# Four layers on one core: another order of VectorE's and ScalarE's work, other queues for small moves, another ranking loop, and halves instead of quarters in a residual

## The chip, the cores and the metric

The kernel runs on 1 core of one Trainium2 chip. The metric is the time of one execution on the device in microseconds (us). One core has TensorE (PE), VectorE (DVE), ScalarE (ACT), GpSimd (POOL) and SyncE (SP), each with its own stream of instructions, and 16 DMA engines. The engines meet through semaphores: an instruction can raise one, and another engine's stream stands still until it has reached a value. SP and ACT also issue the DMA transfers, each in its own stream.

## The reference

Input: `x`, 8 images of 128 channels and 64 x 64 pixels in f32. Four layers follow, each of the form `x = x + layer(group_norm(x))`. Two of them are touched.

Layer 1, per pixel and over a 3 x 3 neighbourhood with reflected edges:

```python
counts = 1 + round(dn * 7)            # from a Laplacian of the channel mean, scaled per image
cn  = xc / norm(xc);  pn = patches / norm(patches)
sim = einsum('bcp,bckp->bkp', cn, pn)              # 9 cosines per pixel
order = argsort(-sim, axis=1)
wts = exp(top_sim) * (arange(9) < kvals);  wts /= sum(wts)
out = einsum('bckp,bkp->bcp', pat_sorted, wts)
enhanced = out + group_norm(x)
return enhanced + w2 @ relu(w1 @ enhanced + b1) + b2
```

Layer 3 sweeps a convolution of 9 taps over the image, down, up, to the right and to the left: each row (then each column) is `row + relu(conv1d(row before))`. The layer's input is added to the result at the end.

## The kernel before

The layers run one after another, with barriers between them; the intermediate results lie in DRAM. The order of work within a layer is written out by hand, one stream for each engine.

**Layer 1.** The 8 images are taken in 4 pairs, `t` = 0 to 3. A pair is cut into 8 blocks of 8 rows (`STEPS`), `c` = 0 to 7. In round `t` two things run at once: the blocks of pair `t` are prepared (their similarities), and the blocks of pair `t - 1` are finished with the weights of the round before. Round 0 only prepares, round 4 only finishes. Between rounds DVE runs `weights(t)`, which needs all blocks of pair `t`, and all engines wait for it.

Preparing block `c` is a chain over the engines: ACT normalizes it (`norm`, L1518), PE transposes it (`turn`, L1431), ACT copies it out of PSUM into `xt` (`copy_turned`, L1530), SP sends it shifted by a column to `xleft` and `xright` in 8 transfers (`shift`, L1303 to L1306). Then five products are made: two on DVE (`side_prods`, L1674 and L1675), two on POOL (`prod_up` L1383, `prod_right` L1389) and the square on ACT (`square`, L1553). DVE sums them over the channels: `side_sums` (L1685, L1681) and `pool_sums` (L1681, three sums, of which the first reads ACT's square). The last raises `summed`, at which the buffers of the products are free. DVE, ACT's `square` and POOL handle block `c - 1` in step `c`.

Finishing block `c`: DVE makes diagonal matrices from the weights (`build`, L1641), one for each of 10 source rows `s` = 0 to 9, with 1, 2, 3, 3, 3, 3, 3, 3, 2, 1 target rows. PE multiplies with them (`gather`, L1456). PE's stream in a step is: `affine` (L1443), gather 0 and 1, `hidden` of image 0 of the block before (L1466), `turn`, gather 2 to 4, `down` of image 0 (L1472), `hidden` of image 1, gather 5 and 6, `down` of image 1, gather 7 to 9. ACT applies `relu` (L1538) to what `hidden` gives and copies out what `down` gives (`copy_ffn`, L1546). POOL then adds twice for each image (`result`, L1397 and L1399), and DVE takes statistics (`stats`, L1659). In each step POOL has the two images of `result` first and then its two products.

`weights(t)`: after the last sums DVE computes inverse norms and raises `cols_ready`, at which SP issues 12 small transfers between partitions (L1362). ACT issues 12 others, of `dots` (L1619), as soon as the sums and its square root are done. DVE waits for all 24 (`cols_shifted`). Then it ranks the nine similarities: for each distance `d` = 1 to 8 three instructions over `9 - d` rows of 64 elements (L1747 to L1749), each waiting for the one before it (`link`).

**Layer 3.** All images lie in SBUF in `state`, in two halves of four images which take turns: while PE convolves the carry of one half (27 matmuls, L2296), DVE adds the other's (L2374) and splits the new carry in two parts (L2359, L2361). Each half's sweep is one step after another; half 1 lags by `LEAD` = 5 steps and so does the last 5 steps of the kernel alone. Meanwhile the layer's input is loaded again and added to columns that the last sweep has passed: columns 32 to 63 by POOL (L2338), 16 to 31 by POOL (L2344), 0 to 15 by DVE (L2397, `add_left`, one image after each of the last steps and four more at the end). ACT issues these loads; the buffer `xres` holds four halves or eight quarters of an image. SP stores each image in two parts of 1 MB when its three additions are done (L2263).

## Time and profile before

| | |
|---|---|
| median of 3 runs | 6150.13 us (6149.94 to 6157.13) |
| the profiled execution's own time | 6150.13 us |
| its span in the profile | 6148.3 us |
| busy in the span: PE, DVE, ACT, POOL | 83%, 67%, 39%, 38% |
| layer 0, 1, 2, 3 (first to last instruction) | 57 to 2557, 2564 to 3571, 3578 to 4424, 4430 to 6148 us |
| layer 1: the four waits of all engines for `weights` | at 2702, 2920, 3140 and 3361 us |

The profile is one execution. Its span counts from the first to the last instruction; the device's time is 1.8 us longer. A busy share is an average over layers that have different limits, so each place that the change touches is read by itself: the timeline of one step, the waits, and the stretches by window. Times in the timeline are counted from the start of the span.

### The profile page before, as it was taken

How to read it: one execution, taken by the hardware profiler on the slowest of the kernel's cores; microseconds unless marked ns; L12 is line 12 of the kernel's file. 1: busy time of each engine (PE TensorE's matmuls, PEld its weight loads, DVE VectorE, ACT ScalarE, POOL GpSimd, SP SyncE). 2: the span in 40 equal slices, each digit the busy share in tenths (PEclk: the TensorE clock that was granted, in tenths of full speed). 3: DMA queues.
4: the chain of work that ended last, by engine and by line, in shares of the span. 5: the costliest groups of instructions: out<-in, count | busy, mean ns of one | idle time of the engine just before them, and what ended most of it. 6: DMA issues, size and time to landing. Idle time of an engine off the chain costs nothing. (4 is left out here: it accounts for less than half of the span.)

```text
span 6148.3 us, 127922 instructions
## 1 busy us (share of the span) xinstructions
PE 5110.6 (83%) x49134; PEld 4074.9 (66%) x49134; DVE 4136.1 (67%) x7276; ACT 2408.4 (39%) x4304; POOL 2325.3 (38%) x1356
## 2 busy tenths in 40 slices
PE   2878787878787878528667859999899999999997
PEld 1656565656565656315445547777699999999987
DVE  5777676767676767669879569999633333455565
ACT  1656565656565656414334245656300000000000
POOL 1535353535353535326435258888500000000021
PEclk9989898989898989759889979999899999999999
DMA  3000000000000000124333210101220000000056
GB/s 140 16 29 16 29 16 29 16 29 16 29 16 29 16 29 16 46 91 143 120 104 122 74 45 37 49 34 49 93 80 0 0 0 0 0 0 0 0 55 137
DMA packets 290007, 268.75 MB, mean 44 GB/s; under 512 B 223392, under 2 KB 224672, under 8 KB 282400
## 3 DMA queue, kind: packets, MB, share of 16 engines
q1 hardware_dynamic: 90304, 245.71, 11.4%
q10 hardware_dynamic: 199264, 17.17, 2.7%
q8 instruction: 277, 4.54, 0.3%
q14 instruction: 162, 1.33, 0.1%
HBM read 156.27 MB, written 67.11 MB: 36 GB/s over the span
## 5 line engine op out<-in xcount | busy, mean ns | idle before, releaser
L2374 DVE SCALAR_TENSOR_TENSOR l_state<-l_conv,l_state 128x256 f32 (+1 forms) x500 | 292.3, 585 | 782.9 <-PE l_conv L2296 782.9
L527 POOL TENSOR_TENSOR l_probs<-l_probs,l_inv 128x1024 f32<-128x1024 f32 x256 | 493.0, 1931 | 565.5 <-DVE l_inv L937 564.9
L2296 PE MATMUL l_conv<-l_carry_hi,l_taps_hi 128*128 128x248 f32 (+2 forms) x4500 | 626.5, 284 | 36.0 <-DVE l_carry_hi L2359 36.0
L2296 PE MATMUL l_conv<-l_carry_lo,l_taps_hi 128*128 128x248 f32 (+2 forms) x4500 | 620.3, 282 | 6.7 <-DVE l_carry_lo L2361 6.7
L2296 PE MATMUL l_conv<-l_carry_hi,l_taps_lo 128*128 128x248 f32 (+2 forms) x4500 | 625.9, 284 | 0.0
L2296 PEld LDWEIGHTS l_conv<-l_carry_hi,l_taps_hi 128*128 128x128 f32 x4500 | 578.0, 190 | 40.0 <-DVE l_carry_hi L2359 39.6
L2338 POOL TENSOR_TENSOR l_state<-l_state,l_xres 128x2048 f32<-128x2048 f32 x8 | 37.1, 4669 | 1478.1 <-DVE l_carry_lo L2361 1478.1
L2147 DVE SCALAR_TENSOR_TENSOR l_acc<-l_xpad,l_w,l_acc 128x1024 f32<-128x1024 f32 x448 | 574.5, 1289 | 14.8 <-ACT l_acc L2048 1.3
L1967 POOL TENSOR_TENSOR l_sum<-l_sum,l_prod 128x1024 f32<-128x1024 f32 x224 | 539.0, 2406 | 111.4 <-ACT l_prod L2064 93.0
L2296 PEld LDWEIGHTS l_conv<-l_carry_hi,l_taps_lo 128*128 128x128 f32 x4500 | 579.1, 190 | 0.0
L2296 PEld LDWEIGHTS l_conv<-l_carry_lo,l_taps_hi 128*128 128x128 f32 x4500 | 573.7, 189 | 8.0 <-DVE l_carry_lo L2361 8.0
L606 PEld LDWEIGHTS l_upper<-l_rows_T,l_hats 128*64 128x64 f32 x16384 | 516.6, 142 | 86.4 <-issue 84.7
L606 PE MATMUL l_upper<-l_rows_T,l_hats 128*64 128x64 f32 x16384 | 551.8, 228 | 0.0
L773 ACT ACTIVATE l_probs<-l_probs,l_shift 128x256 f32<-128x256 f32 x1024 | 507.4, 498 | 103.3 <-DVE l_shift L922 101.6
L590 PE MATMUL l_lower<-l_hats,l_rpe 32*128 32x256 f32 x4096 | 315.2, 423 | 262.5 <-issue 119.9
L517 POOL TENSOR_TENSOR l_hats<-l_table,l_place 128x1024 f32<-128x1024 f32 x256 | 499.2, 1950 | 0.0
L898 DVE TENSOR_SCALAR l_hats<-l_hats 128x1280 f32<-128x1280 f32 x256 | 374.0, 1461 | 169.1 <-ACT l_hats L751 169.0
L513 POOL TENSOR_TENSOR l_hats<-l_table,l_place 128x256 f32<-128x256 f32 x256 | 180.8, 706 | 765.5 <-PE l_upper L606 392.8
L922 DVE CUSTOM_DVE_ANT_0 l_probs<-l_lower,l_bias 128x256 f32<-128x256 f32 x1024 | 370.0, 418 | 58.9 <-PE l_lower L621 45.2
L590 PEld LDWEIGHTS l_lower<-l_hats,l_rpe 32*128 32x128 f32 x4096 | 203.6, 196 | 309.6 <-issue 222.8
L634 PEld LDWEIGHTS l_upper<-all_ident,l_probs 128*128 128x128 f32 x2048 | 258.0, 158 | 196.8 <-issue 124.9
L621 PE MATMUL l_lower<-l_keys,l_q 32*128 32x256 f32 x2048 | 341.4, 463 | 31.0 <-ACT l_bias L764 15.6
(295 smaller groups left out, 9467.8 us busy)
## 6 DMA issues: line engine op xcount, KB each, us to landing
l_xleft<-l_xt SPq DMA_DIRECT2D x64, 283.5 KB
l_xright<-l_xt SPq DMA_DIRECT2D x64, 283.5 KB
stat_xs<-in_x SPq DMA_DIRECT2D x8, 2048.0 KB, 23.0
l_hats<-in_x SPq DMA_DIRECT2D x8, 2048.0 KB, 7.9
l_xraw<-in_x SPq DMA_DIRECT2D x8, 2048.0 KB, 8.6
after_layer<-l_xraw SPq DMA_DIRECT2D x64, 256.0 KB, 2.0
l_xblk<-after_layer SPq DMA_DIRECT2D x32, 512.0 KB, 5.1
l_xsum<-after_layer SPq DMA_DIRECT2D x32, 512.0 KB, 5.6
```

What stands on the lines that cost most here:

```text
L517: pool.tensor_tensor(xhat(ky).rearrange("c (n i) -> c n i", i=W), grid.rearrange("c (n i) -> c n i", n=1).to_broadcast([C, KW, W]), place[ ...
L527: pool.tensor_tensor(part, part, inv[:, u, cols].rearrange("c (j o) -> c j o", o=1).to_broadcast([C, 4, KEYS]), ALU.mult).then_inc(scaled_ ...
L590: last = pe.matmul(bank[r][:, h * YHAT:(h + 1) * YHAT], rpe[rows, ky // 2, GROUP_HEADS * g + h, :], yhat(ky)[rows, :], start=True, stop=True)
L606: last = pe.matmul(bank[4 + half][64 * s:64 * s + 64, n * UNITS:(n + 1) * UNITS], xhat(ky)[:, k * W:(k + 1) * W], rows_T[:, ky % 2, k, 64 ...
L621: last = pe.matmul(bank[2 * half + h][:, k * KEYS:(k + 1) * KEYS], q[rows, i * C:(i + 1) * C], keys[rows, :], start=True, stop=True)
L773: act.activation(probs[:, u, m, :], probs[:, u, m, :], ACT.Exp, scale=-1.0, bias=shift[:, u, m:m + 1], accum_out=sums[:, u, m:m + 1]).then ...
L898: dve.tensor_scalar(slot, slot, 1.0, 0.0, ALU.subtract, ALU.min).then_inc(hats_ready, 1)
L922: last = dve.tensor_tensor_reduce(probs[:, u, m, :], bank[m // 2][:, (m % 2) * KEYS:(m % 2 + 1) * KEYS], bias[:, unit(o, m), :], 1.0, 3.0e ...
L1967: pool.tensor_tensor(part33(blk), part33(blk), rows(prod33[:, j % PRODUCTS, :]), ALU.add).then_inc(added33, 1)
L2147: last = dve.scalar_tensor_tensor(acc, src, tap, acc, op0=ALU.mult, op1=ALU.add)
L2296: last = pe.matmul(conv[h][:, 0:HB * W].rearrange("c (b w) -> c b w", b=HB)[:, :, lo:lo + ncol], w[:, s, k, :], carry[:, h, :, at:at + nco ...
L2374: dve.scalar_tensor_tensor(row, conv[h][:, 0:HB * W].rearrange("c (b w) -> c b w", b=HB), 0.0, row, op0=ALU.max, op1=ALU.add).then_inc(lin ...
```

## The change

Layer 1, four edits. (1) The 12 transfers of `dots` are issued by SP, mixed with its own 12 and after `cols_ready`, and no longer by ACT. (2) ACT's `square` of block `c - 1` moves from behind `enhance` to behind `relu(g, 1)`, just ahead of the last `copy_ffn`. (3) DVE's order in a step changes: sums come between other groups of `build`, and `pool_sums` comes ahead of `build` 7 to 9. (4) The ranking goes row by row instead of distance by distance, with a sum over the rows and a subtraction of one row.

Layer 3, one edit. (5) The residual is added in two halves: the right one by POOL as before, the left one (columns 0 to 31) by DVE in two parts of 32 rows each. POOL's additions of a quarter go. The left halves of images 4 to 7 use the same four buffers as those of images 0 to 3, so each of these loads waits for the additions of an earlier image.

```diff
--- before.py
+++ after.py
@@ -1357,8 +1357,18 @@
                             (inv_avg[lo, 1, 2, 1:H + 1], inv_avg[hi, 1, 1, 1:H + 1]),
                             (inv_avg[first, 0, 0, 1:H + 1], inv_avg[second, 0, 1, 1:H + 1]),
                             (inv_avg[last, 0, 2, 1:H + 1], inv_avg[but1, 0, 1, 1:H + 1]),
+
+                            (dots[hi, 3, :], dots[lo, 5, :]),
+                            (dots[first, 3, :], dots[first, 5, :]),
                         ]
-                        for to, of in moves:
+
+                        more = [
+                            (dots[lo, 8, 0:H - 1], dots[hi, 0, 1:H]),
+                            (dots[last, 8, 0:H - 1], dots[but1, 2, 1:H]),
+                            (dots[hi, 6, 0:H - 1], dots[lo, 2, 1:H]),
+                            (dots[first, 6, 0:H - 1], dots[second, 0, 1:H]),
+                        ]
+                        for to, of in moves + more:
                             sp.dma_start(to, of).then_inc(cols_shifted, 16)
 
                     sp.wait_ge(weights_ready, t + 1)
@@ -1581,8 +1591,6 @@
                         put_stage(t, c, u)
                     if before:
                         enhance(*block_before(t, c, 1), 1 - u)
-                    if t < PAIRS and not (isinstance(c, int) and c == 0):
-                        square(t, c - 1)
                     if t < PAIRS:
                         norm(t, c, u)
                     if before:
@@ -1592,6 +1600,8 @@
                     if before:
                         copy_ffn(g, 1 - u, 0)
                         relu(g, 1)
+                    if t < PAIRS and not (isinstance(c, int) and c == 0):
+                        square(t, c - 1)
                     if before:
                         copy_ffn(g, 1 - u, 1)
                 steps(act, t, step)
@@ -1602,21 +1612,6 @@
                     act.activation(xt[:, t % 2, H + 1, :], xt[:, t % 2, H - 1, :], ACT.Copy)
                     act.wait_ge(norm_sums, t + 1)
                     act.activation(total[:, :], dots[:, 4, :], ACT.Sqrt).then_inc(roots, 1)
-                    act.wait_ge(summed, (t + 1) * STEPS)
-                    for b in range(2):
-                        p = 64 * b
-                        lo, hi = slice(p, p + 63), slice(p + 1, p + 64)
-                        first, second, but1, last = (slice(p + q, p + q + 1) for q in (0, 1, 62, 63))
-                        moves = [
-                            (dots[hi, 3, :], dots[lo, 5, :]),
-                            (dots[first, 3, :], dots[first, 5, :]),
-                            (dots[lo, 8, 0:H - 1], dots[hi, 0, 1:H]),
-                            (dots[last, 8, 0:H - 1], dots[but1, 2, 1:H]),
-                            (dots[hi, 6, 0:H - 1], dots[lo, 2, 1:H]),
-                            (dots[first, 6, 0:H - 1], dots[second, 0, 1:H]),
-                        ]
-                        for to, of in moves:
-                            act.dma_start(to, of).then_inc(cols_shifted, 16)
                     act.wait_ge(sims_ready, t + 1)
                     act.activation(wins[:, :, :], sim[:, :, :], ACT.Exp).then_inc(exps_ready, 1)
             g = PAIRS * STEPS - 1
@@ -1742,11 +1737,12 @@
                 for k in range(K2):
                     last = dve.memset(rank[:, k, :], float(K2 - 1 - k))
                 link(last)
-                for d in range(1, K2):
-                    m = K2 - d
-                    link(dve.tensor_tensor(beats[:, 0:m, :], sim[:, 0:m, :], sim[:, d:K2, :], ALU.is_ge))
-                    link(dve.tensor_tensor(rank[:, d:K2, :], rank[:, d:K2, :], beats[:, 0:m, :], ALU.add))
-                    link(dve.tensor_tensor(rank[:, 0:m, :], rank[:, 0:m, :], beats[:, 0:m, :], ALU.subtract))
+                for j in range(K2 - 1):
+                    m = K2 - 1 - j
+                    link(dve.tensor_tensor(beats[:, 0:m, :], sim[:, j:j + 1, :].to_broadcast([C, m, H]), sim[:, j + 1:K2, :], ALU.is_ge))
+                    dve.tensor_tensor(rank[:, j + 1:K2, :], rank[:, j + 1:K2, :], beats[:, 0:m, :], ALU.add)
+                    link(dve.reduce_sum(total[:, :], beats[:, 0:m, :].rearrange("p k y -> p y k"), axis=LX))
+                    link(dve.tensor_tensor(rank[:, j, :], rank[:, j, :], total[:, :], ALU.subtract))
 
                 link(dve.tensor_tensor(rank[:, :, :], rank[:, :, :], kval[:, :].rearrange("p (o y) -> p o y", o=1).to_broadcast([C, K2, H]), ALU.is_lt))
                 link(dve.tensor_tensor(wins[:, :, :], wins[:, :, :], rank[:, :, :], ALU.mult))
@@ -1780,17 +1776,19 @@
                 def step(c, u):
                     lagging = t < PAIRS and not (isinstance(c, int) and c == 0)
                     if t >= 1:
-                        build(t, c, 0, 1, 2, 3, 4)
+                        build(t, c, 0, 1, 2)
                     if lagging:
                         side_prods(t, c - 1, 1 - u)
                     if t >= 1:
-                        build(t, c, 5, 6)
+                        build(t, c, 3, 4)
                     if lagging:
                         side_sums(t, c - 1)
                     if t >= 1:
-                        build(t, c, 7, 8, 9)
+                        build(t, c, 5, 6)
                     if lagging:
                         pool_sums(t, c - 1)
+                    if t >= 1:
+                        build(t, c, 7, 8, 9)
                     if second_before(t, c):
                         stats(*block_before(t, c, 2), u)
                 steps(dve, t, step)
@@ -2200,11 +2198,10 @@
         taps_lo = mem.sbuf("taps_lo", [C, 4, K, C], FP32R)
         carry_hi = mem.sbuf("carry_hi", [C, HALVES, HB, EDGE + W + EDGE], FP32R)
         carry_lo = mem.sbuf("carry_lo", [C, HALVES, HB, EDGE + W + EDGE], FP32R)
-        SLOTS, MID, QUARTER = 4, W // 2, W // 4
-        xres = mem.sbuf("xres", [C, SLOTS * H * MID])
-        wraws = [xres[:, s * C * K:(s + 1) * C * K].rearrange("c (i k) -> c i k", k=K) for s in range(4)]
-        halves = [xres[:, s * H * MID:(s + 1) * H * MID].rearrange("c (h w) -> c h w", w=MID) for s in range(SLOTS)]
-        quarters = [xres[:, b * H * QUARTER:(b + 1) * H * QUARTER].rearrange("c (h w) -> c h w", w=QUARTER) for b in range(B)]
+        SLOTS, MID = 4, W // 2
+        xres = mem.sbuf("xres", [C, SLOTS, H, MID])
+        wraws = [xres[:, :, :, :].rearrange("c s h w -> c (s h w)")[:, s * C * K:(s + 1) * C * K].rearrange("c (i k) -> c i k", k=K)
+                 for s in range(4)]
         conv = [mem.psum(f"conv{h}", [C, CHUNK]) for h in range(HALVES)]
         wt_ps = [mem.psum(f"wt{h}", [C, CHUNK]) for h in range(2)]
 
@@ -2219,10 +2216,8 @@
         taps_hi_ready = mem.sem("taps_hi_ready")
         edges_zero = mem.sem("edges_zero")
         waits_met = mem.sem("waits_met")
-        half_loaded = [mem.sem(f"half_loaded{k}") for k in range(SLOTS)]
-        quarter_loaded = [mem.sem(f"quarter_loaded{b}") for b in range(B)]
+        res_loaded = [mem.sem(f"res_loaded{k}") for k in range(SLOTS)]
         right_added = mem.sem("right_added")
-        middle_added = mem.sem("middle_added")
         left_added = mem.sem("left_added")
         stored = mem.sem("stored")
 
@@ -2243,9 +2238,9 @@
                     yield LEAD, [(1, s, STEPS[s] - LEAD), (0, s + 1, 0)]
             yield LEAD, [(1, 3, STEPS[3] - LEAD)]
 
-        def residual(b, lo, hi):
-
-            return x_in[b].rearrange("c (h w) -> c h w", w=W)[:, :, lo:hi]
+        def residual(p):
+
+            return x_in[p % B].rearrange("c (h w) -> c h w", w=W)[:, :, MID * (p < B):MID * (p < B) + MID]
 
         block = ctx.enter_context(nc.Block())
 
@@ -2258,8 +2253,7 @@
             for b in range(B):
                 for part in range(2):
                     sp.wait_ge(right_added, b + 1)
-                    sp.wait_ge(middle_added, b + 1)
-                    sp.wait_ge(left_added, b + 1)
+                    sp.wait_ge(left_added, 2 * b + part + 1)
                     sp.dma_start(out[b][:, part * (HW // 2):(part + 1) * (HW // 2)],
                                  state[:, b, part * (H // 2):(part + 1) * (H // 2), :].rearrange("c h w -> c (h w)")).then_inc(stored, 16)
             sp.wait_ge(stored, 32 * B)
@@ -2318,30 +2312,21 @@
                 act.wait_ge(x_loaded[b], 16)
                 last = act.activation(flat_b, flat_b, ACT.Identity, scale=sh.rstd[:, b:b + 1], bias=sh.shift[:, b:b + 1])
             last.then_inc(line_ready[1], 1)
-            for b in range(B):
-                wait(act, right_added, b + 1 - SLOTS)
-                act.dma_start(halves[b % SLOTS], residual(b, MID, W)).then_inc(half_loaded[b % SLOTS], 16)
-            for b in range(B):
-                act.wait_ge(right_added, b // 2 + SLOTS + 1)
-                act.dma_start(quarters[b], residual(b, QUARTER, MID)).then_inc(quarter_loaded[b], 16)
-            for b in range(B):
-                act.wait_ge(middle_added, b + 1)
-                act.dma_start(quarters[b], residual(b, 0, QUARTER)).then_inc(quarter_loaded[b], 16)
+            for p in range(2 * B):
+                if SLOTS <= p < B + SLOTS:
+                    act.wait_ge(right_added, p + 1 - SLOTS)
+                elif p >= B + SLOTS:
+                    act.wait_ge(left_added, 2 * (p + 1 - SLOTS - B))
+                act.dma_start(xres[:, p % SLOTS, :, :], residual(p)).then_inc(res_loaded[p % SLOTS], 16)
 
         @block.gpsimd
         def _(pool):
             for b in range(B):
 
                 pool.wait_ge(lo_ready[b // HB], BEFORE[3] + (W - 2 - MID) + 2)
-                pool.wait_ge(half_loaded[b % SLOTS], 16 * (b // SLOTS + 1))
-                right = state[:, b, :, MID:W]
-                pool.tensor_tensor(right, right, halves[b % SLOTS], ALU.add).then_inc(right_added, 1)
-            for b in range(B):
-
-                pool.wait_ge(lo_ready[b // HB], BEFORE[3] + (W - 2 - QUARTER) + 2)
-                pool.wait_ge(quarter_loaded[b], 16)
-                middle = state[:, b, :, QUARTER:MID]
-                pool.tensor_tensor(middle, middle, quarters[b], ALU.add).then_inc(middle_added, 1)
+                pool.wait_ge(res_loaded[b % SLOTS], 16 * (b // SLOTS + 1))
+                half = state[:, b, :, MID:W]
+                pool.tensor_tensor(half, half, xres[:, b % SLOTS, :, :], ALU.add).then_inc(right_added, 1)
 
         @block.vector
         def _(dve):
@@ -2390,11 +2375,13 @@
             last.then_inc(line_ready[0], 1)
             part(0, 0, 0, 1)
 
-            def add_left(b):
-
-                dve.wait_ge(quarter_loaded[b], 32)
-                left = state[:, b, :, 0:QUARTER]
-                dve.tensor_tensor(left, left, quarters[b], ALU.add).then_inc(left_added, 1)
+            def add_left(*pieces):
+
+                for q in pieces:
+                    b, r = q // 2, q % 2 * (H // 2)
+                    dve.wait_ge(res_loaded[b % SLOTS], 16 * ((B + b) // SLOTS + 1))
+                    half = state[:, b, r:r + H // 2, 0:MID]
+                    dve.tensor_tensor(half, half, xres[:, b % SLOTS, r:r + H // 2, :], ALU.add).then_inc(left_added, 1)
 
             for steps, parts in stretches():
                 if parts[0] == (1, 3, STEPS[3] - LEAD) and len(parts) == 1:
@@ -2402,7 +2389,7 @@
                     for q in range(LEAD):
                         step(1, 3, STEPS[3] - LEAD + q)
                         if q < HB:
-                            add_left(q)
+                            add_left(2 * q, 2 * q + 1)
                     continue
                 if parts[0] == (1, 0, 0):
                     part(1, 0, 0, 1)
@@ -2414,8 +2401,7 @@
                     for h, s, first in parts:
                         step(h, s, i + first)
             dve.wait_ge(lo_ready[1], BEFORE[3] + STEPS[3] + 1)
-            for b in range(HB, B):
-                add_left(b)
+            add_left(*range(2 * HB, 2 * B))
 
 def program(nc, x, table, w, out):
 
```

## Rows read from the trace of the kernel before

**Rows 1.** The head of the page

```profile
span 6148.3 us, 127922 instructions
```

**Rows 2.** A round of layer 1 by window: length, busy time (instructions) by engine

```profile
2960.00:3140.00 180.00, 159.69 (x1184) 104.69 (x1184) 163.48 (x167) 78.23 (x111) 102.06 (x48) 0.96 0.46 147
```

**Rows 3.** Timeline of one step of layer 1: start, length, engine, line [idle before]

```profile
3067.08 1.98 PE L1443 MATMUL l_gather_ps<-l_xsum,l_gdiag 128*128 128x512 f32 x4
...
3076.68 1.48 DVE L1641 TENSOR_TENSOR l_wdiag<-l_diag,l_wsrc 128x576 f32<-128x576 f32 x3
...
3078.08 3.46 DVE L1681 TENSOR_REDUCE l_dots<-l_prod 128x1024 f32 x3
...
3081.26 0.69 ACT L1538 ACTIVATE l_hid<-l_hid_ps,l_b 128x512 f32<-128x512 f32 x1 [0.17 <-PE l_hid_ps L1466]
...
3085.22 2.39 PEld L1456 LDWEIGHTS l_gather_ps<-l_wdiag,l_stage 64*128 64x128 f32 x36 [0.76 <-DVE l_wdiag L1641]
...
3086.09 2.01 POOL L1397 TENSOR_TENSOR l_res<-l_res,l_enh 128x512 f32<-128x512 f32 x1 [3.02 <-ACT l_res L1546]
...
3087.68 1.98 PE L1443 MATMUL l_gather_ps<-l_xsum,l_gdiag 128*128 128x512 f32 x4
```

**Rows 4.** Timelines of other steps, DVE and POOL in each other's way

```profile
3024.28 6.43 POOL L1397 TENSOR_TENSOR l_res<-l_res,l_enh 128x512 f32<-128x512 f32 x1 [3.02 <-ACT l_res L1546]
...
3068.72 4.65 DVE L1641 TENSOR_TENSOR l_wdiag<-l_diag,l_wsrc 128x576 f32<-128x576 f32 x2
...
3069.89 2.86 POOL L1383 TENSOR_TENSOR l_prod<-l_xt 128x1024 f32 x1
```

**Rows 5.** Timeline at the end of round 1

```profile
2887.16 1.98 PE L1443 MATMUL l_gather_ps<-l_xsum,l_gdiag 128*128 128x512 f32 x4
...
2906.47 3.42 DVE L1674 TENSOR_TENSOR l_prod<-l_xt,l_xleft 128x1024 f32<-128x1024 f32 x1 [3.65 <-issue]
...
2918.89 0.20 DVE L1695 COPY l_dots<-l_dots 128x63 f32<-128x63 f32 x1
```

**Rows 6.** Waits of round 0: us in total, times, longest

```profile
DVE l_prod L1674 <- DMA l_xright<-l_xt: 37.2, 4, 19.8
```

**Rows 7.** Timeline of two steps of round 0

```profile
2610.41 0.60 ACT L1530 ACTIVATE l_xt<-l_turn_ps 128x512 f32 x1 [1.38 <-PE l_turn_ps L1431]
...
2621.99 1.22 DVE L1674 TENSOR_TENSOR l_prod<-l_xt,l_xleft 128x1024 f32<-128x1024 f32 x1 [6.27 <-DMA l_xright<-l_xt]
...
2633.47 1.06 ACT L1553 ACTIVATE l_prod<-l_xt 128x1024 f32 x1 [11.13 <-DVE l_dots L1681]
```

**Rows 8.** Timeline of the weights of round 0

```profile
2701.43 9.52 ACTq L1619 DMA_DIRECT2D l_dots<-l_dots  x12
...
2702.82 9.15 SPq L1362 DMA_DIRECT2D l_inv_avg<-l_inv_avg  x12
...
2719.97 0.69 DVE L1747 TENSOR_TENSOR l_beats<-l_sim 128x512 f32<-128x512 f32 x1
...
2731.79 0.76 DVE L1751 TENSOR_TENSOR l_rank_or_wout<-l_rank_or_wout,l_kval 128x576 f32<-128x576 f32 x1
...
2734.00 0.99 DVE L1754 TENSOR_REDUCE l_total<-l_wins 128x64 f32<-128x576 f32 x1
```

**Rows 9.** Layer 3: the first loads of half images, and timeline of a last step

```profile
4477.10 16.63 ACTq L2323 DMA_DIRECT2D l_xres<-after_layer  x4
...
6108.20 0.70 DVE L2374 SCALAR_TENSOR_TENSOR l_state<-l_conv,l_state 128x256 f32<-128x256 f32 x1 [1.80 <-PE l_conv L2296]
...
6110.05 1.21 DVE L2397 TENSOR_TENSOR l_state<-l_state,l_xres 128x1024 f32<-128x1024 f32 x1
```

**Rows 10.** Layer 3 by window; the last three columns: clock, DMA share, GB/s

```profile
4490.00:4500.00 10.00, 10.00 (x86) 10.00 (x85) 3.71 (x11) 0.00 (x0) 0.00 (x0) 1.00 1.29 203
...
6000.00:6060.00 60.00, 58.56 (x478) 57.52 (x478) 43.31 (x54) 0.00 (x0) 20.30 (x8) 1.00 0.93 70
...
6110.00:6115.00 5.00, 3.62 (x30) 3.42 (x29) 2.99 (x6) 0.00 (x0) 0.00 (x0) 1.00 0.99 419
```

## The prediction

> **What bounds the kernel now.** I read the page's head for the span [rows 1], then only the places that the change touches, since layers 0 and 2 are left alone: a round of layer 1 by window [rows 2], the timeline of one of its steps [rows 3], timelines in which VectorE and GpSimd meet [rows 4], the end of a round [rows 5], the waits and timeline of round 0 [rows 6, 7], the weights [rows 8], and layer 3 [rows 9, 10].
>
> In rounds 1 to 3 of layer 1 a step of PE (from `affine` to `affine`) takes 87.68 - 67.08 = 20.60 us [rows 3]. PE is busy for 159.69 / 8 = 19.96 us of it, DVE for 163.48 / 8 = 20.4 us [rows 2]: both are nearly full, but DVE runs ahead. It has built the matrices 7 to 9 by 78.16, and PE takes them at 85.22, 7.1 us later [rows 3]. In round 0 three of the blocks wait for the shifted rows, and in the weights all stand still but DVE and the two queues. At the kernel's end the DMA engines are full with stores (0.99, 419 GB/s) [rows 10].
>
> **Square and sums, rounds 1 to 3.** I count from P, the start of `affine`. The second `relu(g, 1)` ends at 81.26 + 0.69 = P + 14.9 [rows 3]. In the new stream of ACT the square follows it and lasts 1.06 us [rows 7]: P + 15.9. The first of the three `pool_sums` reads it, so DVE waits there, and the sums end 3.4 us later, P + 19.3. Only behind them stands `build` 7 to 9, which PE wanted at 85.22, P + 18.1. The lead of DVE is gone, and each step becomes one ring: hidden, relu, square, sums, build, gather, next step. What is queued behind DVE's wait is the builds, and PE waits for them. Everything else of the new order has slack: `build` 3 to 6 is still done before PE asks for it, and the last `copy_ffn` starts at P + 18.2 in any case.
>
> With undisturbed builds (0.7, 0.5 and 0.3 us, 1.48 together [rows 3]) the last is ready at P + 20.8, its gather takes 0.75 us, a step is 21.6 to 22.9 us. But POOL's additions begin at 86.09, P + 19.0, just ahead of `build` 7. An addition of POOL and a DVE instruction with two inputs from SBUF run one after the other: two builds took 4.65 us around POOL's 2.86 [rows 4]; three take 1.48 where POOL is elsewhere [rows 3]. In [rows 4] DVE was held up first and then POOL's next instruction came in between each time. So I lay them in turn: POOL's first addition to 20.2, build 7 to 20.85, POOL's second (1.15) to 22.0, build 8 to 22.45, POOL's next product (2.2) to 24.65, build 9 to 24.9. Gather 9 adds 0.75 and the hand-over 0.1: P + 25.75. A step costs 25.75 - 20.6 = +5.15 us. The other bound is a DVE that keeps the pair once it has it: in [rows 4] an addition of POOL had to wait until 6.43 us had passed while DVE ran a row of them. Then only the first addition lies ahead (build 9 at 22.3), a step of 23.1, +2.5 us. I take 5.15, since the held-up build is that of the 4.65 us row.
>
> The Trainium skill ("SBUF - State Buffer", section "SBUF: two separate sides") says that this port pair is an exclusive lock which whoever starts first holds for the whole instruction. That gives the 5.15 when each instruction releases it; the 6.43 us row shows that a stream of DVE can hold it longer, which gives 2.5.
>
> Steps 1 to 6 of a round carry the full price: 6 x 5.15 = 30.9. In step 1 the products of block 0 come late and `build` 3 and 4 now stand behind them: 0.9, by laying the new order over its times. The end of a round: before, the last products start at 2906.47 - 2887.16 = P + 19.3 and the sums are done at 2918.89, P + 31.7 [rows 5]. Now DVE is through step 7 at P + 22.0, POOL's last two products fall on it (a 1024-element instruction then takes 3.4 us [rows 5]), and the sums end at about P + 34.2: +2.5. A round: 34.3. Three rounds: **+102.9** (54 to 114).
>
> **Round 0.** There ACT's square waits for the sums of the block before (11.13 us in the row shown) and holds up the next block's `norm`, so `turn_copied` at 2611.0 lets the products start only at 2621.99 [rows 7]. With the square behind `copy_turned`, the next block is turned a step earlier and its shift starts with `summed`, 10 to 11 us ahead of its products, while DVE's own sums take 11.4. DVE's waits for shifted rows, 37.2 us in 4 with the first of 19.8 that stays, lose 37.2 - 19.8 = 17.4 [rows 6]: **-17** (-10 to -17.4).
>
> **Weights, the transfers.** Both queues issued 12 at once: ACT 9.52 us from 2701.43, SP 9.15 us from 2702.82 [rows 8], all but at the same time, and DVE waits for the last. Now SP issues 24 after `cols_ready`: 12 x 0.75 = 9.0 us more on the path, with nothing to hide them, in four rounds **+36** (24 if the single rows go faster, 38 at most).
>
> Here a rule of the Trainium skill speaks for the move ("DMA: Bandwidth & Descriptors", section "Issuing engines are not separate DMA queues"): issuing from several engines saves only the sequencer's time, usually small beside the transfer. By "usually small" the move would cost next to nothing and the sum would lose 36 us. In the rows the sequencer's time is the large part, 0.75 us for each of 24 transfers of at most 16 KB.
>
> **Weights, the ranking.** Before: 24 linked instructions from 2719.97 to 2731.79, 11.82 us [rows 8], a third (3.94) for each kind. Now, for the same sizes: comparisons 3.94; additions 3.94 less 8 x 0.11, as nothing waits for them; sums over the rows, which are strided: 0.99 where a plain instruction of the same 576 elements takes 0.76 [rows 8], so 3.94 plus between 0.9 (in proportion) and 1.9 (0.24 each); 8 subtractions of 64 elements, 0.26 each, 2.1. Together 14.0 to 14.9, +2.2 to +3.1 per round, **+10.5** in four (8.6 to 12.5).
>
> **Layer 3.** Two parts of 1.21 us instead of one [rows 9] fit in the last steps: DVE sat idle for 1.80 us [rows 9] before its next addition. POOL's quarters go; in the stretch with all eight PE lost only 60 - 58.56 = 1.4 us [rows 10]: **-1.4**. The price is at the end. The left halves of images 4 to 7 need a buffer that images 0 to 3 leave only in the last steps, when the stores already fill the DMA engines. A half has 8192 pieces of 128 bytes; four of them, with nothing else running, moved at 203 GB/s [rows 10] and held ACT's queue 16.63 us [rows 9]: 4.19 MB / 203 = 20.6 us for 4. In full DMA engines this is added to the stores, and behind the last of them come an addition and its store: +1 us. **+21.6**. Bounds: 9.9 us at the stores' 419 GB/s, if the small pieces slip in between, and 28 if they go slower beside the stores.
>
> **The sum** on the profiled execution's own 6150.13: 102.9 - 17 + 36 + 10.5 - 1.4 + 21.6 = 152.6, so 6302.7. That execution is the median of the runs, and I give 6303.
>
> **Rivals.** (A) Undisturbed order of DVE: it keeps the port pair behind POOL's first addition, a step costs 2.5. For it the 6.43 us row, against it the 4.65. 18 steps x 2.65 less: 6255. (B) The new order of the steps costs nothing in rounds 1 to 3, as the 7.1 us lead absorbs it, or as the wait for the square is shorter than I lay it. Against it: lead does not help where the wait repeats in each step. 102.9 less: 6200. (C) The loads at the end or the collisions with POOL cost more than in the rows taken (the last loads starve behind the stores, build 9 and the next round's first builds are held too): 1 to 2 us a step more, 6330 to 6345. (D) Faster: the new order takes DVE out of POOL's way. In a step of [rows 4] DVE lost 3.2 us on two builds, and more on a product. The rest of the change costs 36 + 10.5 + 20.2 - 17 = 50, so it decides from 50 / 21 = 2.4 us saved a step; at 5 us it gives 6150 + 50 - 105 = 6095. Against it: PE has only 20.6 - 19.96 = 0.64 us to give in a step [rows 2].
>
> **Chances.** Forecast 0.50, A 0.22, B 0.10, C 0.12, D 0.03; the rest, 0.03, is a mixture near no change. The range reaches from A with a cheaper end (6255 less 12 for the loads, and some for the transfers) to the beginning of C: 6238 to 6335. A measurement of this kernel can tell a difference of 0.2% (12 us) from none: faster by more 0.03, within it 0.01, slower 0.96.
>
> **What would show it.** In the profile after: a wait of DVE's L1681 for ACT's square of 4 us or so in 21 steps; steps of about 25.7 us from L1443 to L1443, with PE waiting for L1641; builds 7 to 9 with 5 us in the place of 1.5; round 0 without waits of 5 to 6 us for the shifted rows; SP issuing 24 transfers in 18 us in each of the weights and DVE's wait there at 19 us; loads on ACT's queue among the stores, and a DMA share near 1 for 62 us at the end. The prediction fails if a step grows by less than 2 us (then the ring is not closed: the square must be ready before DVE wants it), or if the loads at the end vanish among the stores.

## The result and the profile after

The change makes the kernel slower: 6379.66 us (median of 4 runs, 6375.53 to 6383.16) against 6152.47 (4 runs, 6149.94 to 6157.13), a ratio of 1.0368 with a 95% interval of 1.035 to 1.0386. The forecast of 6303 (6238 to 6335) had the sign and missed the size: its sum of 152.6 us stands against 222.7 us between the two profiled spans.

The head of the page after answers to [rows 1]:

```profile
span 6371.0 us, 127916 instructions
```

Here is where the 222.7 us lie, measured between the same marks in both traces (first copy of `weights`, start of each `affine`, first load of layer 3):

| term | forecast, us | measured, us |
|---|---|---|
| layer 0, whose code is the same | 0 | +2.4 |
| round 0 | -17 | -16.0 |
| six steps of each of rounds 1 to 3 | +95.4 | 525.1 - 371.2 = **+153.9** |
| last step to `weights`, rounds 1 to 3 | +7.5 | 115.7 - 92.8 = **+22.9** |
| transfers, four waits of DVE | +36 | +33.2 |
| ranking, four times | +10.5 | +9.1 |
| layer 3 | +20.2 | 1739.6 - 1718.0 = +21.6 |
| the rest (starts of the rounds above all) | 0 | -4.4 |

Two terms miss by 58.5 and 15.4 us, the others are within 5 us each. So the question is a step of rounds 1 to 3. It was 20.6 us before and I forecast 25.75. Now 15 of the 18 steps take 27.5 or 30.7 us, the other three 26.4 to 28.1, and the mean is 29.2. The timeline of a step of round 3, which answers to [rows 3] (start, length, engine, line, in brackets the idle time before):

```profile
3420.15 3.78 PE L1453 MATMUL l_gather_ps<-l_xsum,l_gdiag 128*128 128x512 f32 x4
...
3437.85 1.46 ACT L1548 ACTIVATE l_hid<-l_hid_ps,l_b 128x512 f32<-128x512 f32 x2
...
3439.21 1.05 ACT L1563 ACTIVATE l_prod<-l_xt 128x1024 f32 x1
...
3440.40 3.47 DVE L1676 TENSOR_REDUCE l_dots<-l_prod 128x1024 f32 x3 [9.89 <-ACT l_prod L1563]
...
3443.45 1.27 POOL L1407 TENSOR_TENSOR l_res<-l_res,l_enh 128x512 f32<-128x512 f32 x1 [3.02 <-ACT l_res L1556]
3443.78 5.52 DVE L1636 TENSOR_TENSOR l_wdiag<-l_diag,l_wsrc 128x576 f32<-128x576 f32 x3
3444.80 1.67 POOL L1409 TENSOR_TENSOR l_res<-l_res,l_xres 128x512 f32<-128x512 f32 x1
3445.39 3.20 PE L1466 MATMUL l_gather_ps<-l_wdiag,l_stage 64*128 64x192 f32 x24 [2.74 <-DVE l_wdiag L1636]
3446.43 2.66 POOL L1393 TENSOR_TENSOR l_prod<-l_xt 128x1024 f32 x1
...
3449.36 1.54 PE L1466 MATMUL l_gather_ps<-l_wdiag,l_stage 64*128 64x64 f32 x12 [0.77 <-DVE l_wdiag L1636]
3450.83 2.07 PE L1453 MATMUL l_gather_ps<-l_xsum,l_gdiag 128*128 128x512 f32 x2
```

The ring is the forecast one, link by link: hidden, relu, square, sums, builds 7 to 9, gather, next step. DVE waits for the square, the builds take 5.52 us because POOL's two additions and its product take turns with them, and PE waits 2.74 and then 0.77 us. What is not as forecast is PE's own part. The four `affine` matmuls take 3.78 us where they took 1.98, and the sums begin at 40.40 - 20.15 = P + 20.25 instead of P + 15.9. The windows say why (length, busy time of PE, PEld, DVE, ACT and POOL; then clock, DMA share, GB/s). The first three lie around the waits of the step before, the next two in the middle of this one, the last covers 220 us of round 2:

```profile
3412.00:3414.00 2.00, 0.00 (x0) 0.00 (x0) 2.00 (x3) 1.86 (x2) 1.23 (x1) 1.00 0.89 255
3414.00:3416.00 2.00, 1.29 (x12) 1.12 (x12) 2.00 (x2) 0.00 (x0) 1.92 (x3) 0.86 0.82 301
3416.00:3418.00 2.00, 1.90 (x16) 1.36 (x12) 2.00 (x2) 0.00 (x0) 2.00 (x1) 0.50 0.52 126
...
3428.00:3430.00 2.00, 2.00 (x6) 0.85 (x6) 2.00 (x4) 0.79 (x2) 0.00 (x0) 0.73 0.00 0
3430.00:3432.00 2.00, 1.13 (x9) 0.72 (x9) 0.50 (x1) 1.12 (x2) 0.00 (x0) 1.00 0.00 0
...
3024.00:3244.00 220.00, 189.97 (x1158) 121.03 (x1158) 150.02 (x148) 76.90 (x110) 76.49 (x43) 0.84 0.36 116
```

PE stood still from 3412 to 3414, still at the full 2.4 GHz; just behind this wait the granted clock is 0.50, 1.2 GHz, and it comes back only at about 3429, nine us into the next step. Over the round the clock is 0.84 where [rows 2] had 0.96. DVE is busy for 150 of 220 us: what was the fuller engine now waits.

Steps of both lengths have the same two waits of PE for the builds, 2.74 and 0.77 us. What differs is how long the clock is down: 7.0 us in a step of 27.5 us, 13.6 us in one of 30.7. Two steps of round 3 that follow each other:

```profile
3361.98:3389.49 27.51, 23.12 (x150) 15.04 (x148) 20.80 (x21) 10.04 (x14) 10.53 (x7) 0.87 0.37 120
3389.49:3420.15 30.66, 26.27 (x151) 16.68 (x149) 20.82 (x21) 10.04 (x14) 10.55 (x7) 0.78 0.34 108
```

The end of round 2, which answers to [rows 5]:

```profile
3218.85 2.93 PE L1453 MATMUL l_gather_ps<-l_xsum,l_gdiag 128*128 128x512 f32 x3
...
3239.05 3.47 DVE L1676 TENSOR_REDUCE l_dots<-l_prod 128x1024 f32 x3 [9.83 <-ACT l_prod L1563]
...
3242.43 5.79 DVE L1636 TENSOR_TENSOR l_wdiag<-l_diag,l_wsrc 128x576 f32<-128x576 f32 x3
3242.67 2.72 POOL L1393 TENSOR_TENSOR l_prod<-l_xt 128x1024 f32<-128x1024 f32 x1 [23.13 <-DVE l_dots L1676]
...
3249.35 1.20 DVE L1669 TENSOR_TENSOR l_prod<-l_xt,l_xleft 128x1024 f32<-128x1024 f32 x1
...
3259.55 0.20 DVE L1690 COPY l_dots<-l_dots 128x63 f32<-128x63 f32 x1
```

In the last step builds 7 to 9 stand ahead of the last products, and POOL's last two products start in the same instant: the builds take 5.79 us. `weights` starts at P + 40.7 where [rows 5] had P + 31.7.

Round 0, against [rows 6]: only the first wait for the shifted rows is left.

```profile
DVE l_prod L1669 <- DMA l_xright<-l_xt: 20.3, 1, 20.3
```

The weights of round 0, against [rows 8]. The first two lines are of the kernel before: the start of `weights`, and the first instruction behind the wait for the shifted columns. The others are of the kernel after:

```profile
2701.20 0.19 DVE L1695 COPY l_dots<-l_dots 128x63 f32<-128x63 f32 x1
...
2713.08 0.15 DVE L1706 COPY l_inv_avg<-l_inv_avg 128x1 f32<-128x1 f32 x1 [10.23 <-DMA l_inv_avg<-l_inv_avg]
```

```profile
2687.59 0.19 DVE L1690 COPY l_dots<-l_dots 128x63 f32<-128x63 f32 x1
...
2707.45 0.15 DVE L1701 COPY l_inv_avg<-l_inv_avg 128x1 f32<-128x1 f32 x1 [18.21 <-DMA l_dots<-l_dots]
...
2714.34 0.69 DVE L1742 TENSOR_TENSOR l_beats<-l_sim 128x512 f32<-128x512 f32 x1
...
2715.68 1.00 DVE L1744 TENSOR_REDUCE l_total<-l_beats 128x64 f32<-128x512 f32 x1
...
2728.45 0.76 DVE L1747 TENSOR_TENSOR l_rank_or_wout<-l_rank_or_wout,l_kval 128x576 f32<-128x576 f32 x1
```

From the start of `weights` to the columns 19.86 us pass (before 11.88), in the ranking 14.11 (before 11.82). Of its instructions only the strided sums cost more than a plain one of their size, 1.00 against 0.69 us for 512 elements (for 192 elements both take 0.36).

Layer 3 at the end, the timeline and then two windows, against [rows 9, 10]:

```profile
6307.78 39.65 ACTq L2320 DMA_DIRECT2D l_xres<-after_layer  x4
...
6363.09 2.36 DVE L2384 TENSOR_TENSOR l_state<-l_state,l_xres 128x1024 f32<-128x1024 f32 x2 [12.26 <-DMA l_xres<-after_layer]
```

```profile
6325.00:6330.00 5.00, 0.00 (x0) 0.00 (x0) 0.05 (x1) 0.00 (x0) 0.00 (x0) 0.70 1.03 424
...
6329.00:6371.00 42.00, 0.00 (x0) 0.00 (x0) 9.45 (x8) 0.00 (x0) 0.00 (x0) 0.50 1.06 303
```

The last four halves are loaded among the stores, each addition waits for its load, and the DMA engines are full (1.06) while they move only 303 GB/s.

### The profile page after: what moved, and what is told of

The parts are those of the page before. It is cut to its first block and busy times, and to the rows that moved or that the text cites. A ratio compares the mean times of both kernels' runs of the same rounds, so it can differ in the third digit from the quotient of the medians.

```text
span 6371.0 us, 127916 instructions
## 1 busy us (share of the span) xinstructions
PE 5211.8 (82%) x49134; PEld 4132.8 (65%) x49134; DVE 4159.3 (65%) x7316; ACT 2407.6 (38%) x4304; POOL 2260.0 (35%) x1348
## 5 line engine op out<-in xcount | busy, mean ns | idle before, releaser
L1466 PEld LDWEIGHTS l_gather_ps<-l_wdiag,l_stage 64*128 64x128 f32 x3840 | 320.8, 217 | 186.6 <-DVE l_wdiag L1636 115.2
L1466 PE MATMUL l_gather_ps<-l_wdiag,l_stage 64*128 64x192 f32 (+2 forms) x3840 | 367.1, 346 | 77.3 <-DVE l_wdiag L1636 77.2
```

The source lines that it names most:

```text
L1466: last = pe.matmul(gather_ps[u][b][:, (s - 2 + first) * W:(s - 1 + final) * W], stage[at, u, s, :], matrices(s)[at, dx, :, :].rearrange("p ...
```

## The experiments

After the result I had one theory: the ring costs 5.15 us a step at full clock, as forecast, and its waits make PE lose the clock, which costs the rest. Its rivals: the taking turns of DVE and POOL costs more than I laid; the moved transfers or the late square alone do it. All kernels below are the changed one with one edit, but the last. The kernel before, run with them, took 6157.26 us (with the first four) and 6158.48 (with the others). This table is worked out from the traces: six steps of rounds 1, 2 and 3, and the way from the last step's start to `weights`.

| kernel | six steps, us | last step to `weights`, us |
|---|---|---|
| before | 123.9, 123.6, 123.7 | 31.7, 30.5, 30.6 |
| after | 175.2, 173.3, 176.6 | 37.5, 40.7, 37.5 |
| square back | 124.7, 123.6, 125.9 | 31.4, 31.0, 32.9 |
| DVE's order back | 136.2, 127.6, 127.7 | 33.1, 33.1, 34.4 |
| PE filled | 156.1, 154.4, 154.5 | 36.5, 36.5, 36.5 |
| POOL behind the builds | 140.1, 141.5, 141.4 | 37.6, 37.6, 37.6 |
| ACT's transfers back | 170.8, 170.7, 170.7 | 40.8, 40.7, 40.7 |
| ranking back | 171.9, 179.7, 166.0 | 40.8, 37.5, 40.8 |
| quarters back | 168.2, 176.6, 176.7 | 40.7, 40.8, 40.8 |

**The square back in its place (e1_square_back).**

```diff
                     if before:
                         enhance(*block_before(t, c, 1), 1 - u)
+                    if t < PAIRS and not (isinstance(c, int) and c == 0):
+                        square(t, c - 1)
                     if t < PAIRS:
                         norm(t, c, u)
...
-                    if t < PAIRS and not (isinstance(c, int) and c == 0):
-                        square(t, c - 1)
```

> The changed kernel (6379.7 us, steps of 27.5 and 30.7 us in rounds 1 to 3) with ACT's square at its old place ahead of norm; DVE's new order stays. Theory (the ring hidden, relu, square, sums, build 7 to 9 makes the steps long, and the clock falls because of it): the ring is open, steps of 20.6 to 21.5 us, the granted clock of rounds 1 to 3 back to 0.94 or more, and round 0 loses its 16 us gain: 6215 to 6240 us. Rival 1 (DVE's new order alone makes the steps long, by its collisions with POOL): steps stay over 24 us, over 6290 us. Rival 2 (late square alone would be harmless): no change beyond round 0, 6395 us.

Measured: 6221.04 us (6218.2 to 6227.25), ratio 1.0106 (1.0089 to 1.0123). Six of its steps by window:

```profile
3010.00:3133.00 123.00, 117.85 (x886) 77.66 (x886) 123.00 (x120) 59.88 (x84) 85.21 (x36) 1.00 0.48 153
```

A step is back at 20.6 us (15 of the 18; the other three take 21.7 or 21.8), though DVE keeps its new order. What is left over the kernel before is 6221.04 - 6157.26 = 63.8 us between the medians and 72.5 us between the profiled spans. In the traces the transfers (33.2), the ranking (9.1) and layer 3 (22.3) make up most of it. Without the late square round 0 gains nothing: it is 4.2 us longer than before.

**DVE's order back, the square left late (e2_order_back).**

```diff
                     if t >= 1:
-                        build(t, c, 0, 1, 2)
+                        build(t, c, 0, 1, 2, 3, 4)
                     if lagging:
                         side_prods(t, c - 1, 1 - u)
                     if t >= 1:
-                        build(t, c, 3, 4)
+                        build(t, c, 5, 6)
                     if lagging:
                         side_sums(t, c - 1)
                     if t >= 1:
-                        build(t, c, 5, 6)
+                        build(t, c, 7, 8, 9)
                     if lagging:
                         pool_sums(t, c - 1)
-                    if t >= 1:
-                        build(t, c, 7, 8, 9)
```

> The changed kernel with DVE's old order of a step (builds 0 to 4, products, builds 5 and 6, side sums, builds 7 to 9, pool sums); the square stays late. Theory (it takes both edits to close the ring, as builds 7 to 9 no longer stand behind the wait for the square): steps of 20.6 to 22 us, round 0 keeps its gain: 6195 to 6235 us. Rival (the late square alone closes a ring through builds 0 to 4 of the next step): steps of 24 us or more, over 6270 us.

Measured: 6220.88 us (6219.39 to 6222.55), ratio 1.0105 (1.0088 to 1.0121). Six steps and a bit, by window:

```profile
3004.00:3131.00 127.00, 118.45 (x882) 77.80 (x883) 116.17 (x112) 60.03 (x84) 74.80 (x36) 1.00 0.47 150
```

In every other step or so the first sum still waits for the square, up to 5.4 us, but builds 7 to 9 no longer stand behind it. In rounds 2 and 3 steps take 20.6 and 21.95 us in turn, at full clock. In round 1 two steps are longer, 25.85 and 26.65 us, and in these the clock was at 0.50 for 3.4 and 6.8 us. In the 18 steps DVE's new order alone (the experiment above) costs 3 us and the late square alone 20, of which these two steps are 11; together they cost 154. It takes both to close the ring.

**PE kept busy in its waits (e3_pe_filled).** Five more matmuls ahead of gather 7 and three ahead of gather 9, of which nothing uses the result.

```diff
+            def idle_work(count):
+                for _ in range(count):
+                    pe.matmul(hid_ps[0][:, 0:2 * C], sh.ident[:, :], w1T[:, :, :].rearrange("c h o -> c (h o)"), start=True, stop=True)
...
+                    if before and t < PAIRS and not (isinstance(c, int) and c == 0):
+                        idle_work(5)
+                    if t >= 1:
+                        gather(t, c, u, 7, 8)
+                    if before and t < PAIRS and not (isinstance(c, int) and c == 0):
+                        idle_work(3)
                     if t >= 1:
-                        gather(t, c, u, 7, 8, 9)
+                        gather(t, c, u, 9)
```

> The changed kernel with 8 more matmuls of 256 columns in each of steps 1 to 7 of rounds 1 to 3, 5 ahead of gather 7 and 3 ahead of gather 9, whose results nothing reads. PE has some 4 us of more work in each step, in places where it waits for DVE. Theory (half of the long step is the granted clock, which fell to 1.2 GHz when PE waited there): the clock stays at 2.4 GHz, the step goes to 25.7 to 26.7 us, 6310 to 6335 us: more work, less time. Rival (the step is long through collisions and hand-overs of DVE and POOL, the clock is beside the point): steps of 27.5 to 31 us or more, 6380 us or more.

Measured: 6307.04 us (6296.29 to 6312.07), ratio 1.024 (1.0223 to 1.0258): 72.6 us less than the changed kernel, with more work, and 3 us below the range expected. End of a step of round 3 and the round by window:

```profile
3392.57 3.47 DVE L1686 TENSOR_REDUCE l_dots<-l_prod 128x1024 f32 x3 [4.95 <-ACT l_prod L1573]
...
3394.66 2.32 PE L1480 MATMUL l_hid_ps<-l_w1T,all_ident 128*128 128x256 f32 x10
...
3395.96 5.54 DVE L1646 TENSOR_TENSOR l_wdiag<-l_diag,l_wsrc 128x576 f32<-128x576 f32 x3
...
3397.58 1.25 PE L1466 MATMUL l_gather_ps<-l_wdiag,l_stage 64*128 64x192 f32 x12 [0.60 <-DVE l_wdiag L1646]
...
3399.99 1.56 PE L1480 MATMUL l_hid_ps<-l_w1T,all_ident 128*128 128x256 f32 x6
...
3402.36 1.98 PE L1453 MATMUL l_gather_ps<-l_xsum,l_gdiag 128*128 128x512 f32 x4
```

```profile
3275.00:3490.00 215.00, 191.35 (x1296) 126.96 (x1294) 165.23 (x158) 78.05 (x110) 87.50 (x48) 0.97 0.37 118
```

The ring and the collision are untouched (builds 5.54 us, against 5.52), PE's waits are cut, the clock stays at 0.97, and 17 of the 18 steps take 25.71 to 25.77 us: the forecast's 25.75. The step shown begins at 3376.60, so the sums start at P + 15.97, where I had laid 15.9, and builds 7 to 9 end at P + 24.9. DVE's wait for the square is 4.95 us instead of 9.89. The 18 steps take 465.0 us: (465.0 - 371.2) / 18 = 5.2 us a step are the ring with its collision at full clock, and (525.1 - 465.0) / 18 = 3.3 us a step are the clock. The changed kernel itself says the same: its steps have the same waits, and those that are longer spend longer at 0.50.

**POOL's additions behind the builds (e7_pool_behind_builds).** The two additions for image 1 wait until DVE has built matrices 7 to 9.

```diff
                     if second_before(t, c):
+                        if t < PAIRS:
+                            pool.wait_ge(diag_built, c * SOURCES + (t - 1) * STEPS * SOURCES)
+                            pool.sem_inc(waits_met, 1)
                         result(c + ((t - 1) * STEPS - 2), u, 1)
```

> The changed kernel with one more wait on POOL: in rounds 1 to 3 the additions for image 1 wait until DVE has built matrices 7 to 9 of the step before. Theory (collisions on DVE's and POOL's common way to SBUF cost 4 us in the ring): builds 7 to 9 take 1.5 us in the place of 5.5. If the shorter wait of PE also keeps the clock up, steps of 22.9 to 23.5 us, 6250 to 6275 us; if the clock falls all the same, steps of 25 to 27 us, 6300 to 6320 us. Rival (the builds are slow for another cause): builds stay at 5.5 us, 6375 us or more.

Measured: 6270.38 us (6266.09 to 6279.11), ratio 1.0189 (1.0172 to 1.0206). The middle and the end of a step of round 3, which begins at 3384.52, then the head of the next, and behind it six steps of round 2 by window:

```profile
3394.00 2.22 PE L1469 MATMUL l_gather_ps<-l_wdiag,l_stage 64*128 64x192 f32 x24 [0.90 <-DVE l_wdiag L1639]
...
3401.67 3.47 DVE L1679 TENSOR_REDUCE l_dots<-l_prod 128x1024 f32 x3 [2.33 <-ACT l_prod L1566]
...
3405.05 1.49 DVE L1639 TENSOR_TENSOR l_wdiag<-l_diag,l_wsrc 128x576 f32<-128x576 f32 x3
3405.86 2.53 PE L1469 MATMUL l_gather_ps<-l_wdiag,l_stage 64*128 64x192 f32 x36 [1.94 <-DVE l_wdiag L1639]
...
3407.65 4.99 DVE L1639 TENSOR_TENSOR l_wdiag<-l_diag,l_wsrc 128x192 f32<-128x192 f32 x3
...
3408.32 1.98 PE L1456 MATMUL l_gather_ps<-l_xsum,l_gdiag 128*128 128x512 f32 x4
```

```profile
3010.00:3152.00 142.00, 120.76 (x904) 78.57 (x900) 124.86 (x117) 60.55 (x85) 65.65 (x37) 1.00 0.43 137
```

Without POOL beside them the builds take 1.49 us, PE waits for 1.94 us there, the clock stays at 1.00, and most steps are 23.8 us (six of them 141). This is not yet the ring without a collision, for the collision has partly moved: POOL's late additions and products meet DVE at the head of the next step, where builds 0 to 2 take 4.99 us. Builds 3 and 4 then come late, PE waits another 0.90 us for them, and the sums begin at P + 17.15. In four of the 18 steps this second wait is missing, and they take 22.5 to 22.7 us. So the ring alone costs about 22.5 - 20.6 = 1.9 us a step and the collision at the builds 25.75 - 22.5 = 3.3 us at full clock, and with it go PE's longer waits and the fall of the clock.

**The transfers of `dots` back on ACT (e4_act_transfers).**

```diff
-                        for to, of in moves + more:
+                        for to, of in moves:
                             sp.dma_start(to, of).then_inc(cols_shifted, 16)
...
+                    act.wait_ge(summed, (t + 1) * STEPS)
+                    for b in range(2):
...
+                        for to, of in moves:
+                            act.dma_start(to, of).then_inc(cols_shifted, 16)
```

> The changed kernel with the 12 transfers of dots issued by ACT again, beside SP's 12. Theory (each issue holds its queue for 0.75 us and nothing hides it): DVE's wait for the shifted columns is 11.6 us again in the place of 19.9, in four rounds 33 us less: 6340 to 6352 us. Rival (issuing from two engines saves next to nothing, the transfers themselves set the wait): 6375 us or more.

Measured: 6340.24 us (6327.4 to 6341.35), ratio 1.0293 (1.0278 to 1.0309). The weights of round 0:

```profile
2686.15 9.50 ACTq L1620 DMA_DIRECT2D l_dots<-l_dots  x12
2687.53 9.14 SPq L1363 DMA_DIRECT2D l_inv_avg<-l_inv_avg  x12
...
2697.78 0.15 DVE L1707 COPY l_inv_avg<-l_inv_avg 128x1 f32<-128x1 f32 x1 [10.21 <-DMA l_inv_avg<-l_inv_avg]
```

The four ways to the columns are 11.86, 11.57, 11.57 and 11.59 us again, 33.2 less than after. The six-step stretches are also 12.9 us shorter in all and the ends 6.5 longer, from another mix of steps of 27.5 and 30.7 us. Together these are 39.6 of the 45.3 us between the two profiled spans; the medians lie 39.4 apart. The rival expected 6375 us or more and fell.

**The ranking back (e5_rank_back), the quarters back (e6_quarters_back).** Core of the two edits:

```diff
-                for j in range(K2 - 1):
...
+                for d in range(1, K2):
+                    m = K2 - d
+                    link(dve.tensor_tensor(beats[:, 0:m, :], sim[:, 0:m, :], sim[:, d:K2, :], ALU.is_ge))
+                    link(dve.tensor_tensor(rank[:, d:K2, :], rank[:, d:K2, :], beats[:, 0:m, :], ALU.add))
+                    link(dve.tensor_tensor(rank[:, 0:m, :], rank[:, 0:m, :], beats[:, 0:m, :], ALU.subtract))
```

```diff
+            for b in range(B):
+                act.wait_ge(middle_added, b + 1)
+                act.dma_start(quarters[b], residual(b, 0, QUARTER)).then_inc(quarter_loaded[b], 16)
...
-            add_left(*range(2 * HB, 2 * B))
+            for b in range(HB, B):
+                add_left(b)
```

> The changed kernel with the ranking by distance again. Theory: the ranking takes 11.8 us a round in the place of 14.1, 9 us less in four: 6368 to 6373 us. Rival (ACT's exponentials or the extremes are late anyway and cover it): no change, 6378 us or more.

> The changed kernel with the old residual of layer 3 (a half and a quarter by POOL, a quarter by DVE, all loaded before the last steps). Theory (the loads of the left halves of images 4 to 7 take 20 us from the full DMA engines at the end, POOL's quarters cost PE 1.4 us): 18 to 22 us less, 6356 to 6362 us, and the end goes at over 400 GB/s from the first store to the last. Rival (small pieces slip in between the stores and the extra time of layer 3 is a lag between load, addition and store): 8 to 12 us less.

The ranking back: 6360.78 us (6357.98 to 6364.88), ratio 1.0326 (1.031 to 1.034). Each ranking takes 11.82 us again, 9.1 us less in four. The time fell by 18.9, to below the 6368 to 6373 expected, and what goes beyond 9.1 can't be given to the ranking: the table shows its six steps at 171.9, 179.7 and 166.0 us, a spread larger than the effect. By its total this run settles nothing; the 9.1 us are read in the trace. The quarters back: 6356.94 us (6343.54 to 6361.45), ratio 1.0313 (1.0297 to 1.0329). Its end by window:

```profile
6316.00:6357.00 41.00, 13.86 (x108) 13.06 (x107) 16.52 (x21) 0.00 (x0) 0.00 (x0) 0.78 0.95 402
```

The stores run at 402 GB/s without the loads between them. Layer 3 takes 1723.2 us, against 1739.6 after; over all kernels here it is 1718.0, 1720.6 and 1723.2 with quarters and 1737.0 to 1741.0 with halves, so the halves cost 14 to 23 us. The rival's 8 to 12 us fell.

**The kernel before, with the late square in round 0 alone (b1_late_square_round0).** There nothing is built and no ring can close, so the gain of round 0 should stand alone.

```diff
--- before.py
-                    if t < PAIRS and not (isinstance(c, int) and c == 0):
+                    if 0 < t < PAIRS and not (isinstance(c, int) and c == 0):
                         square(t, c - 1)
...
                         relu(g, 1)
+                    if t == 0 and not (isinstance(c, int) and c == 0):
+                        square(t, c - 1)
```

> The kernel before with one edit: in round 0 alone, where nothing of a block before has to be finished, ACT's square comes behind copy_turned; rounds 1 to 3 are as before. Theory (in round 0 the square's wait for the sums held up the next block's norm, turn and shift): DVE's three waits for shifted rows go, 16 us less than before, 6136 to 6142 us, faster than both kernels. Rival (the gain of round 0 came from the new order of transfers or sums): no change, 6152 us or more.

Measured: 6135.6 us (6134.83 to 6142.11), ratio 0.9961 (0.9948 to 0.9975), faster than both kernels by little but clearly: its slowest run is below the fastest of the kernel before (6154.14). Its waits for the shifted rows in round 0:

```profile
DVE l_prod L1676 <- DMA l_xright<-l_xt: 20.4, 1, 20.4
```

`weights(0)` starts at 2687.94 us, 13.3 earlier than in [rows 8]'s kernel. Layer 0, whose code is the same, took 2.7 us more here, so from the start of layer 1 to `weights(0)` it is 121.7 us against 137.7: 16.0 less, the same as in the changed kernel. Between the medians lie 22.9 us, with an interval of 15 to 32. Between the profiled spans it is only 8.2 (6140.1 against 6148.3), since one step of round 1 took 25.85 us, 3.4 us of it at a clock of 0.50, and layer 3 2.6 us more.

## Why the prediction was wrong

**The step that failed** is "A step costs 25.75 - 20.6 = +5.15 us", and with it "Steps 1 to 6 of a round carry the full price: 6 x 5.15". Every link of the ring is there, and at full clock the price is right: with PE kept busy six steps of three rounds come to 156.1 + 154.4 + 154.5 - 371.2 = +93.8 us, forecast 95.4. What failed is what the price leaves out. I laid PE's part of the ring by the durations of [rows 3], all taken at a clock of 1.00, though the same sum said that PE would now stand idle for 25.75 - 19.96 = 5.8 us of each step. With these waits the granted clock fell to 0.50 and came back only nine us into the next step. That lengthens the very way from P to the square, from 15.9 to 20.25 us, and the last gather to 1.54 (0.89 with PE kept busy): 30.7 us in the steps where it bites fully. Measured +153.9 us where +95.4 stood, and 153.9 - 93.8 = 60 us are the clock, to which the prediction gave no term.

**The end of a round**, "+2.5", is the second. Measured 22.9 / 3 = +7.6. With PE kept busy it is still 36.5 us, +5.5 over the mean of 30.95 before: "DVE is through step 7 at P + 22.0" took builds 7 to 9 of the last step at their undisturbed length, while POOL's last two products, released by the same sums, take turns with them (5.8 us instead of 1.5). The rest is the clock again: 40.7 where the last step lost it fully.

The other steps held. *Round 0:* -16.0 for -17, one wait of 20.3 us left. *Collision:* builds 7 to 9 take 5.52 us, laid from P + 19.3 to P + 24.9, so the two-sided choice between turns and a DVE that keeps the pair went the right way. By the Trainium skill ("SBUF — State Buffer", section "SBUF: two separate sides") an instruction of GpSimd, or one of VectorE with two inputs from SBUF, that has started holds the ports they share to its end. The trace agrees: the three builds take 5.52 us with POOL's instructions between them and 1.49 without. *Transfers:* +33.2 for +36. The Trainium skill's "usually small" for a sequencer's time ("DMA: Bandwidth & Descriptors", section "Issuing engines are not separate DMA queues") did not hold for transfers this small: the same 24 cost 19.84 us from one queue and 11.57 from two. *Ranking:* +2.28 a round, at the low end of 2.2 to 3.1. *Layer 3:* +21.6 for +20.2, between 14 and 23 over several kernels; the loads went as additions to full DMA engines, as laid.

**The rivals.** A (DVE keeps the pair, 23.1 us a step) did not happen by itself; the experiment that puts POOL's additions behind the builds comes near it, with 22.5 to 23.8 us a step. B (the lead absorbs it) fell: it is what each of the two edits does alone, and not what both do. C had the right side and the wrong reason: neither loads nor collisions in the steps cost more than laid, and its 6330 to 6345 is short of 6379.66 too. D fell. Of the signs to look for, DVE's wait of 4 us was 9.9, the steps of 25.7 were 27.5 or 30.7; once PE is kept busy they are 4.95 and 25.75. What the chances lacked was a rival in which the waits of PE cost more than their length.

Beside the granted clock of the windows, the rule of the Trainium skill that fits is in "TensorE: Matmul & The Clock Gate", section "Part 1: The HAM clock gate": the array runs at one of two rates, and recent work of PE decides which. The traces agree: the granted clock is 1.00 or 0.50, it fell behind PE's waits, and the kernel with more matmuls runs 1.1% faster.

Open: why behind the same waits the clock stays down for 7.0 us in some steps and 13.6 in others, and so a mix that differs from kernel to kernel; why DVE kept POOL waiting for 6.43 us in a row of [rows 4] and takes turns elsewhere. Layer 0's +2.4 us is scatter: with the same code, layer 1 starts between 2563.1 and 2567.5 us in the ten traces.

## What to carry to other kernels

Two harmless moves can close a ring together: when one puts a producer later and the other puts a consumer's work behind it on the same engine, lay out the whole step once more, and test each move alone. When that layout leaves TensorE idle for a few us in each step, price it a second time with its matmuls at 1.2 GHz, and make this the upper end. And look for the one place where a late instruction is free: the late square pays in round 0, where nothing is queued behind it.

## What the runs showed of the hardware that was not expected

- Waits of PE for the builds of 2.74 and 0.77 us in each step were followed by a granted clock of 0.50, for 7.0 us in some steps and 13.6 in others; waits of 0.90 and 1.94 us a step left it at 1.00, and so did waits of 0.60 and 0.30 us. Eight matmuls more in a step made it 25.75 us instead of 29.2 in the mean.
- Full DMA engines (share 1.06) moved 303 GB/s when loads of 128-byte pieces were mixed with the stores, 424 GB/s with hardly any of them (0.04 of 2.12 MB).
- A strided sum of 512 elements takes 1.00 us on DVE, a plain operation of the same size 0.69; with 192 elements both take 0.36.
